# A decoder layer: VectorE finishes a projection in its own step, tiles are turned into projection banks, and a norm is one group earlier

## The diff under test

Five things are done. (1) VectorE calls `finish` for a step's item in that step, behind the maxima, in place of at the start of the next step. (2) In a hole the two tiles are turned into the two projection banks in place of the turned banks; `BEFORE` holds, for each user of a bank, the user before it, and `bank_free` waits for that one's low part. (3) The feed-forward stage's first norm is done in group 14 in place of group 15 and spread over more steps; its input is loaded a group earlier. (4) Its root on ScalarE stands in step 8 of group 14 in place of step 6 of group 15. (5) Behind the self-attention's last root, ScalarE runs an exponential on one column into an unused tile.

```diff
+    BANK = {item: ("proj", n % 2) for n, item in enumerate(ORDER)}
+    users = list(PROLOGUE)
+    for g, steps in enumerate(SCHEDULE):
+        for step, item in enumerate(steps):
+            pair = [("T", g, 2 * step), ("T", g, 2 * step + 1)]
+            if item:
+                users.append(item)
+                BANK.update({tile: ("turned", e) for e, tile in enumerate(pair)})
+            else:
+                made_so_far = sum(user[0] != "T" for user in users)
+                BANK.update({tile: ("proj", (made_so_far + e) % 2) for e, tile in enumerate(pair)})
+            users += pair
+    users += EPILOGUE
+    BEFORE, latest = {}, {}
+    for user in users:
+        BEFORE[user] = latest.get(BANK[user])
+        latest[BANK[user]] = user
...
-        if g == GROUPS - 2:
+        if g == GROUPS - 3:
             load_x2(0)
...
-            if last and step == 2:
-                pool.wait_ge(held.bo_loaded, 16)
-                add_bo(nc, held, 0, 0)
+            if g == GROUPS - 2 and step < T:
+                if step == 0:
+                    pool.wait_ge(held.bo_loaded, 16)
+                add_bo(nc, held, 0, 0, [step])
...
-            if last and step == 6:
+            if g == GROUPS - 2 and step == 8:
                 held.norm2.root(nc, 0)
...
         before.norm.root(nc, NB - 1)
+        before.scalar_exp_table()
...
     def norm_first(step):
-        if step in (3, 4):
-            for i in (2 * step - 6, 2 * step - 5):
-                norm2.stats(nc, 0, i, x2)
-        if step == 6:
+        for i in {3: [0], 4: [1], 5: [2], 8: [3]}.get(step, []):
+            norm2.stats(nc, 0, i, x2)
+        if step == 8:
             norm2.variance(nc, 0)
-        if step == 7:
+        if step == 12:
             norm2.inverse(nc, 0)
-        if step in (7, 8):
-            norm2.scale(nc, x2, x2, (2 * step - 14, 2 * step - 13))
+        norm2.scale(nc, x2, x2, {12: [0], 13: [1, 2], 15: [3]}.get(step, []))
...
     def vector_group(g):
-            if not left:
-                finish(item_before(g, step))
...
                 for tile in tiles:
                     max_tile(*tile)
+                finish(item)
                 for tile in tiles:
                     recip(*tile)
...
-            if last:
+            if g == GROUPS - 2:
                 norm_first(step)
...
-    def bank_free(item):
-        if NUMBER[item] < 2:
+    def bank_free(user):
+        other = BEFORE[user]
+        if other is None:
             return
-        other = ORDER[NUMBER[item] - 2]
-        if other[0] == "O":
+        if other[0] == "T":
+            pe.wait_ge(pt_lo, TILES * other[1] + other[2] + 1)
+        elif other[0] == "O":
...
     def turn(g, t):
-        wait(pe, pt_lo, T * head + k - 1)
+        bank_free(("T", g, t))
...
-            ins = nc.tensor.transpose(tpsum[:, k % 2, i * P:(i + 1) * P],
+            ins = nc.tensor.transpose(bank_of(("T", g, t))[:, i * P:(i + 1) * P],
```

More of the change, by code:

```diff
@@ L150, in __init__, with add_bo @@
         self.softmax = [sc.sb(n, [P, 2, T]) for n in ("negmax", "den", "rden")]
-def add_bo(nc, held, u, c):
+def add_bo(nc, held, u, c, tiles=None):
     x2, T = held.x2[:, u, :, :], held.norm2.T
     nc.gpsimd.wait_ge(held.y_loaded[u], 16 * c + 16)
-    for i in range(T):
+    for i in range(T) if tiles is None else tiles:
         nc.gpsimd.tensor_tensor(x2[:, i, :], x2[:, i, :], held.bo[:, :], ALU.add).then_inc(held.norm2.summed, 1)
@@ L199, in self_attention @@
     negmax, den, rden = sc.sb("negmax", [P, T]), sc.sb("den", [P, T]), sc.sb("rden", [P, T])
-    norm = Norm(sc, T, D)
+    norm, unused = Norm(sc, T, D), sc.sb("unused", [P, 1])
     wraw, craw = sc.sb("wraw", [P, NWP, D]), sc.sb("craw", [P, K, S])
@@ L430, in scalar_batch, with scalar_exp_table @@
             x1_hi_tile(b, 1)
+    def scalar_exp_table():
+        act.wait_ge(norm.have_std, NB)
+        act.activation(unused[:, :], norm.std[:, 0:1], ACT.Exp, scale=0.0)
     me.scalar_begin, me.scalar_batch, me.x1_hi_tile = scalar_begin, scalar_batch, x1_hi_tile
+    me.scalar_exp_table = scalar_exp_table
     def split_x_lo(b, ks):
@@ L771, in hole @@
         return step >= 0 and SCHEDULE[g][step] is None
-    def item_before(g, step):
-        return SCHEDULE[g][step - 1] if step else SCHEDULE[g - 1][-1] if g else PROLOGUE[-1]
+    BANK = {item: ("proj", n % 2) for n, item in enumerate(ORDER)}
[15 more added lines that the diff above has]
+        latest[BANK[user]] = user
     def head_done(g, step):
@@ L806, in cross_attention, with bank_of @@
     wv_loaded, c_loaded, x_loaded, bias_ready = held.wv_loaded, held.c_loaded, held.x_loaded, held.bias_ready
-    def bank_of(item):
-        return projp[:, NUMBER[item] % 2, :]
+    def bank_of(user):
+        kind, n = BANK[user]
+        return (projp if kind == "proj" else tpsum)[:, n, :]
     def sides(e):
@@ L1012, in pt_hi_tile @@
             act.wait_ge(before.y_stored, 16 * NB)
-        nc.scalar.copy(pt[:, t % LAG, HI, :], tpsum[:, t % 2, :]).then_inc(pt_hi, 1)
+        nc.scalar.copy(pt[:, t % LAG, HI, :], bank_of(("T", g, t))).then_inc(pt_hi, 1)
     def o_first(g, n):
@@ L1132, in pt_lo_tile @@
         dve.wait_ge(pt_hi, TILES * g + t + 1)
-        nc.vector.tensor_tensor(pt[:, t % LAG, LO, :], tpsum[:, t % 2, :], as_f32(pt[:, t % LAG, HI, :]),
+        nc.vector.tensor_tensor(pt[:, t % LAG, LO, :], bank_of(("T", g, t)), as_f32(pt[:, t % LAG, HI, :]),
                                 ALU.subtract).then_inc(pt_lo, 1)
@@ L1216, in vector_all @@
         before.x1_lo_tile(NB - 1, 3)
[L1217 to L1221, removed]
+        max_tile(0, 0)
+        max_tile(0, 1)
+        recip(0, 0)
+        recip(0, 1)
+        finish(PROLOGUE[5])
+        max_tile(0, 2)
+        max_tile(0, 3)
+        recip(0, 2)
+        recip(0, 3)
         for g in range(GROUPS):
```

## The program it belongs to

```python
# x, ctx: (8, 512, 512) float32; H = 16 heads of 64 in the cross-attention
x = layernorm(x + self_attention(x, W))           # one head; scores masked to the upper triangle
x = layernorm(x + cross_attention(x, ctx, ctx))   # below
x = layernorm(x + ffn(x))                         # shared product + expert product * (sum of top-2 weights)

def cross_attention(Q, K, V):
    q, k, v = Q @ Wq + bq, K @ Wk + bk, V @ Wv + bv      # split into heads
    att = softmax((q / sqrt(8)) @ k.T)
    return (att @ v) @ Wo + bo
```

## Baseline

| what | value |
|---|---|
| time, median of 3 runs | 2000.66 us (1999.54 to 2001.34) |
| profiled execution, its own time | 2001.44 us |
| its span in the trace | 1999.7 us |
| TensorE matmul busy | 1960.5 us, 98% |
| VectorE busy | 1502.5 us, 75% |
| ScalarE busy | 1153.3 us, 58% |
| GpSimd busy | 713.7 us, 36% |
| maximum of a tile, VectorE L1087 | 682 ns, 512 of them |
| copy of a turned tile, ScalarE L1013 | 590 ns, 512 |
| subtraction for its low part, VectorE L1133 | 686 ns, 512 |
| scaling of a tile, GpSimd L938 | 694 ns, 512 |

### One profiled run, no edit

The page is one execution under the profiler, slowest core; times in us unless marked ns, Lnnn a source line. Parts: engine busy times, 40 slices in busy tenths (PEclk is TensorE's granted clock), DMA queues, the critical chain, the costliest instruction groups (busy, mean ns, idle before and its releaser), DMA issues. The chain is left out here.

```text
span 1999.7 us, 29670 instructions
## 1 busy us (share of the span) xinstructions
PE 1960.5 (98%) x9856; PEld 1639.3 (82%) x9856; DVE 1502.5 (75%) x3144; ACT 1153.3 (58%) x2470; POOL 713.7 (36%) x839
## 2 busy tenths in 40 slices
PE   8999999999999999999999999999999999879998
PEld 7888888778888888888888888888888887658887
DVE  5666666777777777777777777777777777767887
ACT  5446544666766666676666667666666766532221
POOL 2222432232333333233333323333332334246663
PEclk9999999999999999999999999999999999989999
DMA  5777777764453626435452744535264454031221
GB/s 211 275 282 288 294 282 295 272 202 133 136 181 93 190 79 200 139 131 190 127 190 79 243 131 139 182 92 190 80 200 137 133 175 131 22 132 43 85 85 64
DMA packets 111223, 326.49 MB, mean 163 GB/s; under 512 B 9056, under 2 KB 9056, under 8 KB 107104
## 3 DMA queue, kind: packets, MB, share of 16 engines
q1 hardware_dynamic: 111072, 324.59, 48.3%
HBM read 207.12 MB, written 83.89 MB: 146 GB/s over the span
## 5 line engine op out<-in xcount | busy, mean ns | idle before, releaser
L938 POOL TENSOR_SCALAR c_prob<-c_prob,all_rden 128x512 f32<-128x512 f32 x512 | 349.2, 694 | 939.5 <-DVE all_rden L1093 938.4
L985 ACT ACTIVATE c_prob<-a_score,all_negmax 128x512 f32<-128x512 f32 x512 | 347.7, 684 | 369.3 <-DVE all_negmax L1087 368.8
L1133 DVE TENSOR_TENSOR c_pt<-a_turned,c_pt 128x512 fp32r<-128x512 f32 x512 | 330.7, 686 | 55.2 <-ACT c_pt L1013 51.5
L1087 DVE TENSOR_REDUCE all_negmax<-a_score 128x1 f32<-128x512 f32 x512 | 328.4, 682 | 6.4 <-PE a_score L1288 2.2
L1288 PE MATMUL a_score<-c_ks,c_qs 128*128 128x512 f32 x1024 | 279.1, 393 | 9.4 <-ACT c_prob L985 9.1
L1312 PE MATMUL a_av<-c_pt,c_vs 128*128 128x512 f32 x1024 | 279.4, 393 | 1.3 <-DVE c_pt L1133 1.3
L1299 PEld LDWEIGHTS a_turned<-all_ident,c_prob 128*128 128x128 f32 x2048 | 239.9, 141 | 49.6 <-DVE c_pt L1133 12.2
L1299 PE MATMUL a_turned<-all_ident,c_prob 128*128 128x128 f32 x2048 | 270.7, 274 | 9.4 <-DVE c_pt L1133 7.6
L1013 ACT CAST c_pt<-a_turned 128x512 fp32r<-128x512 f32 x512 | 274.3, 590 | 4.6 <-PE a_turned L1299 3.1
L1288 PEld LDWEIGHTS a_score<-c_ks,c_qs 128*128 128x128 f32 x1024 | 191.3, 189 | 50.8 <-ACT c_prob L985 10.1
L1093 DVE RECIPROCAL all_rden<-all_den 128x1 f32<-128x1 f32 x512 | 83.8, 164 | 198.1 <-ACT c_prob L985 198.0
(11 more groups left out here) (164 smaller groups left out, 2712.9 us busy)
## 6 DMA issues: line engine op xcount, KB each, us to landing
all_first_buffer<-ctxT_scratch SPq DMA_DIRECT2D x64, 512.0 KB, 7.5
c_wk<-wk_scratch SPq DMA_DIRECT2D x64, 512.0 KB, 3.8
c_wq<-wq_scratch SPq DMA_DIRECT2D x64, 512.0 KB, 4.9
all_second_buffer<-x1T_scratch SPq DMA_DIRECT2D x16, 2048.0 KB, 12.7
c_ks<-c_ks SPq DMA_DIRECT2D x128, 256.0 KB, 3.5
ctxT_scratch<-s_csp SPq DMA_DIRECT2D x8, 2048.0 KB, 7.4
c_y<-y_steps_scratch SPq DMA_DIRECT2D x16, 1024.0 KB, 5.5
y_steps_scratch<-c_y SPq DMA_DIRECT2D x15, 1024.0 KB, 5.5
```

Of the source, the lines that this page charges most:

```text
L938: nc.gpsimd.tensor_scalar(prob[:, n % 2, i, :], prob[:, n % 2, i, :], rden[:, n % 2, i:i + 1], 1.0, ALU.mult, ALU.mult).then_inc(p_ready, 1)
L985: nc.scalar.activation(prob[:, n % 2, i, :], spsum[:, i % 2, :], ACT.Exp, bias=negmax[:, n % 2, i:i + 1], scale=1.0, accum_out=den[:, n % ...
L1087: nc.vector.tensor_reduce(negmax[:, n % 2, i:i + 1], spsum[:, i % 2, :], AX.X, ALU.max, negate=True).then_inc(smax, 1)
L1133: nc.vector.tensor_tensor(pt[:, t % LAG, LO, :], tpsum[:, t % 2, :], as_f32(pt[:, t % LAG, HI, :]), ALU.subtract).then_inc(pt_lo, 1)
```

## A guess before measuring

The prediction took TensorE to set the end, with gains only in steps without a projection. Its terms summed as 8 + 4 - 3 + 3 = 12 us, so 1989 us, in a range of 1981 to 1997.

## Timing with the edit

About level: a run takes 0.34% less time than it did.

The kernel takes 1994.34 us (median of six, 1991.62 to 1994.69) where the kernel before took 2000.19 us in the same comparison: ratio 0.9966, 95% interval 0.9954 to 0.9977. It is faster, by half of what was forecast. The profiled execution took 1994.23 us; its span is 1992.5 us.

A forecast was written before the change was run, and what follows sets the result against it.

The forecast's parts named there:

- A new order on VectorE buys nothing in the middle: Middle stretch of cross-attention: TensorE is busy all of 100 us at full clock, so reordering the same VectorE instructions gains nothing.
- Scores that wait for an exponential: Steps without a projection: finishing after the maxima and the norm a group earlier take about 8 of 9.1 us.
- Turns waiting for a subtraction: Steps without a projection: the projection banks double the depth, gaining 4 of 7.6 us of turns' waits for an emptied bank.
- The projection after a hole gives 3 us back: It must wait for the hole's first tile, a copy and a subtraction of 0.59 and 0.69 us, partly covered; 3 us lost.
- Perhaps 3 us come back from the clock: Over 1680 to 1770 us, clock 0.94 is worth 5.4 us at full speed; shorter gaps perhaps return 3.
- The norm is hidden in the last group but one: Norm adds under 1.5 us to any VectorE step and two table loads to ScalarE; TensorE's slack should hide them.
- The other side: Projection's rest ahead of the reciprocals delays every full step, 0.1 us in 240 steps, giving 2013 us; slower had 0.05.

## Looking back

### Why the time fell by 6 us and not by 12

The main cause of the gain, outright: VectorE finishes a projection in its own step. That alone takes the kernel from 2001.3 to 1986.1 us: in the profiled executions 5.4 us in the middle groups, 6.1 in the last and 2.2 in the first. The norm's new place, together with the exponential on one column, takes it on to 1978.8 us. The main cause of the loss: turning the tiles of a hole (a step without a projection) into the projection banks then costs 15.6 us, and 1994.3 us are left. In numbers -15.3 - 7.3 + 15.6 = -7.0 us, against -5.9 us where the two kernels were compared directly; the sum must come out so, as these are steps of one path, and the difference is that of two comparisons. In another order the parts weigh otherwise: with finishing alone put back into the next step the changed kernel took 2024.6 us, 30.2 more. Of the 7.3 us the exponential has by estimate 0.6, read from the start of the first group; with the norm alone put back into the last group the changed kernel took 2002.9 us, 8.6 more.

Point by point:

- *A new order on VectorE buys nothing in the middle, as TensorE is busy for 100 us of 100 there.* Wrong by 5.4 us. The output projection waited 0.23 us in each of the 14 middle groups for the bank that VectorE emptied a step late, and its followers a little more; every kernel that finishes in its own step takes 1241.1 us for the middle groups, the kernel before 1246.5. The matmul row hid it behind the drawn ends of the turns (the transposes of a tile); the weight-load row had it, 3.3 us in 14 waits.
- *Scores that wait for an exponential, 9.1 us, go nearly all, 8 us.* Right: 0.9 us are left. With finishing moved alone 4.4 us were left; the norm's move took 2.5 of them, and the exponential on one column, for which the prediction had no term, 1.0 in the first group.
- *Turns waiting for a subtraction: 4 of 7.6 us gained.* Right in kind: 1.2 us are left, though turns that wait for GpSimd went from 1.7 to 2.6.
- *The projection after a hole gives 3 us back.* This is the step that failed most: the term was mis-sized, as seven projections waited 14.0 us in place of 3. It was priced as a copy and a subtraction that begin when the tile is turned. But in the order of each engine's program the copy stands behind an exponential, that waits for a maximum, and that stands behind VectorE's work for the step before; in one hole the turned tile lay 2.77 us until its subtraction began. With ScalarE's copy ahead of the exponentials the wait fell to 8.4 us and the time to 1983.2 us; with VectorE's subtraction ahead of the maxima too, to 1.2 us and 1979.1 us.
- *Perhaps 3 us come back from the clock.* Half right. The granted clock over the last group rose from 0.94 to 0.98. But in the first group, over 340 to 400 us, it fell from 0.97 to 0.94; with the turned banks put back alone it is 1.00 there. Of the 15.9 us by which the changed kernel's span is longer than that kernel's, 6.3 are TensorE busy longer with the same instructions.
- *The norm is hidden in the last group but one.* Right, but only with the new order (at its dearest step the norm takes 1.6 us of VectorE, where under 1.5 was counted): the middle takes 1241.1 us with and without the norm, yet 1251.2 us with finishing put back into the next step, 4.7 more than before.
- *The other side: the rest ahead of the reciprocals delays every full step.* It did not: in the middle groups every step of the changed kernel takes 5.43 to 5.46 us, as most did before, and those at the output projections, 5.67 us the longest before, became shorter.

The forecast of 1989 us summed to 12 us. With 14.0 in place of 3 for the new wait and the middle's 5.4 us added, the same sum is 6.4 us, against 5.9 measured: two errors that partly cancel. That the time lies within the forecast range is thus in part luck: without the middle's 5.4 us, which was not foreseen, the sum would be 1 us. That the two waits go, of scores and of turns, was foreseen for the right reason.

### What to carry to other kernels

A deeper buffer moves a wait to whoever needs the buffer next; price that wait by everything that stands ahead of the emptying instruction in each engine's program order, not by the emptying itself. Measure the parts of a change one by one: here one part cost 15.6 us under a net gain of 6. A wait can cost more than its own length where the clock falls behind it: with the norm put back, 3.8 us more of idle time came with 5.9 us more of TensorE busy. A busy share of 100% on TensorE does not exclude waits: look at the weight loads' row, and at the period of a step.

### What the runs showed of the hardware that was not expected

Waits of 2 us did not always lower the clock. In the first group of the changed kernel, waits of 2.03 and 2.15 us stood in stretches whose granted clock was 0.86, between the levels of 1.2 and 2.4 GHz in the mean, and 12 matmuls behind one of them took 4.54 us in place of 3.0. In the last group, waits of 2.53 and 2.15 us, ending at 1688.75 and 1704.80 us, stood in stretches at full clock (windows of the changed kernel):

```profile
1681.00:1704.00 23.00, 18.23 (x98) 14.60 (x96) 16.30 (x32) 14.44 (x34) 7.38 (x10) 1.00 0.21 64
1703.00:1726.00 23.00, 19.33 (x100) 16.06 (x100) 16.90 (x33) 15.16 (x35) 5.51 (x8) 1.00 0.09 24
```

The Trainium skill (TensorE: Matmul & The Clock Gate, Part 1) says that the default state is throttled and activity releases the throttle. That agrees with the fall in the first group; it does not tell why the last group was spared, and no run here does.
